# S of a strip in two halves, known blocks ahead of whole rows, and relu ahead of the degree factor in a graph convolution on one core

**Profiler page.** The page is one execution under the profiler, slowest core; times in us unless marked ns, Lnnn a source line. Parts: engine busy times, 40 slices in busy tenths (PEclk is TensorE's granted clock), DMA queues, the critical chain, the costliest instruction groups (busy, mean ns, idle before and its releaser), DMA issues.

```text
span 1041.6 us, 7237 instructions
## 1 busy us (share of the span) xinstructions
PE 932.1 (89%) x2304; PEld 422.2 (41%) x2304; DVE 542.2 (52%) x818; ACT 213.8 (21%) x336; POOL 150.4 (14%) x200
## 2 busy tenths in 40 slices
PE   0098498678889998999999999999999999999997
PEld 0043133233434443444444444444454444444444
DVE  4184396777587888687989997850010000000002
ACT  3613605243432223223320000000010000000001
POOL 2120120302030202023323331000010000000001
PEclk9999799889999999999999999999999999999999
DMA  9999999999999999999999888888898888889201
GB/s 381 422 422 421 419 422 419 421 419 420 411 418 420 420 420 384 418 421 420 404 370 409 306 310 299 310 303 317 314 328 321 302 320 307 322 309 314 103 30 61
DMA packets 54661, 363.36 MB, mean 349 GB/s; under 512 B 6416, under 2 KB 6416, under 8 KB 16736
## 3 DMA queue, kind: packets, MB, share of 16 engines
q1 hardware_dynamic: 50832, 350.51, 85.6%
q0 software_dynamic: 3792, 12.39, 3.1%
HBM read 358.68 MB, written 4.19 MB: 348 GB/s over the span
## 4 chain that ended last, share of the span: by engine, by line
PE 60%; DMA 19%; issue 12%; DVE 6%; POOL 2%; ACT 1%; SPq 1%; DVEq 0%; POOLq 0%
PE acc L716 58%; DMA slot<-adj 11%; DMA slot<-adj_t 7%; DVE halves L597 3%; DVE halves L601 1%; PE aux L746 1%; DVE S L605 1%; POOL slot L509 1%; PE aux L729 1%; DMA xg<-x 1%; POOL factor L540 1%; ACT slot L563 1%; SPq L482 1%; DVE stats L616 0%; DVE parked L668 0%
## 5 line engine op out<-in xcount | busy, mean ns | idle before, releaser
L716 PE MATMUL acc<-slot,S 128*128 128x512 f32 x2048 | 907.0, 602 | 82.7 <-ACT S L575 50.7
L716 PEld LDWEIGHTS acc<-slot,S 128*128 128x128 f32 x2048 | 390.6, 193 | 576.2 <-issue 521.4
L597 DVE TENSOR_TENSOR halves<-slot 128x1024 f32<-128x1024 f32 x178 | 218.6, 1228 | 81.8 <-DMA slot<-adj_t 75.1
L563 ACT ACTIVATE slot<-slot 128x1536 f32<-128x1536 f32 (+3 forms) x96 | 152.5, 1589 | 305.0 <-DMA slot<-adj 304.9
L686 DVE TENSOR_TENSOR halves<-acc,parked 128x512 f32<-128x512 f32 x14 | 9.7, 692 | 256.2 <-PE acc L716 250.2
L605 DVE TENSOR_TENSOR S<-S,halves 128x512 f32<-128x512 f32 x162 | 114.9, 709 | 5.5
L601 DVE TENSOR_TENSOR halves<-halves 128x512 f32<-128x512 f32 x162 | 114.3, 706 | 5.5
L582 ACT ACTIVATE aux<-aux,factor 128x128 f32<-128x128 f32 x60 | 16.7, 341 | 317.3 <-PE aux L746 317.3
L540 POOL TENSOR_TENSOR factor<-degree,minus_half 128x4 f32<-128x4 f32 x16 | 21.8, 1361 | 377.1 <-DVE degree L648 377.1
L509 POOL TENSOR_TENSOR slot<-slot,ident 128x128 f32<-128x128 f32 x64 | 60.2, 969 | 50.8 <-DVE halves L597 50.7
L575 ACT ACTIVATE S<-xg,bias,scale 128x128 f32<-128x128 f32 x64 | 26.3, 482 | 179.0 <-POOL bias L547 179.0
(11 more groups left out here) (35 smaller groups left out, 90.9 us busy)
## 6 DMA issues: line engine op xcount, KB each, us to landing
slot<-adj_t SPq DMA_DIRECT2D x256, 1024.0 KB, 8.0
slot<-adj SPq DMA_DIRECT2D x40, 1024.0 KB, 14.5
slot<-adj SPq DMA_DIRECT2D x44, 768.0 KB, 9.8
xg<-x POOLq DMA_DIRECT2D x17, 256.0 KB, 6.3
slot<-adj SPq DMA_DIRECT2D x8, 512.0 KB, 8.7
parked<-x POOLq DMA_DIRECT2D x14, 256.0 KB, 4.2
out<-parked POOLq DMA_DIRECT2D x13, 256.0 KB, 3.4
slot<-adj SPq DMA_DIRECT2D x4, 256.0 KB, 4.5
```

Of the source, the lines that this page charges most:

```text
L563: nc.scalar.activation(piece, piece, ACT.Copy, accum_out=far_sums[:, r.strip % 2, r.part, r.chunk:r.chunk + 1]).then_inc(far_summed, 1)
L597: nc.vector.tensor_tensor(out=halves[:], in0=slot[slots[n]][:, 0:2], in1=slot[slots[n]][:, 2:4], op=ALU.add).then_inc(halved, 1)
L716: last = nc.tensor.matmul(acc[s["bank"]][:], S[:, r.column, t, :], slot[slots[n]][:, t], start=k == s["begin"] and t == 0, stop=k == s["en ...
```

**Old kernel.**

| | before |
|---|---|
| time, median of 3 runs | 1044.29 us |
| profiled execution: time / span | 1043.34 / 1041.6 us |
| TensorE matmul busy | 932.1 us (89%) |
| of it the blocks, line 716 | 907.0 us, 2048 matmuls |
| VectorE / ScalarE / GpSimd busy | 542.2 / 213.8 / 150.4 us |
| moved by DMA, mean rate | 363.36 MB, 349 GB/s |
| first matmul of a block | 49.6 us after the start |
| mean granted clock of TensorE | 0.979 |

**Computes.**

```python
h = maximum((x - mean(x)) / sqrt(var(x) + 1e-5), 0)      # by row of x
A = adj + eye(8192)
d = sum(A, axis=1) ** -0.5
out = x + relu((d[:, None] * A * d[None, :]) @ (h @ W.T))
```

**Patch.** S of a strip is made in two parts of two quarters each (`PARTS`), each as soon as the far rows of its quarters are summed, and a block is multiplied in two halves, each when its part of S is ready. A column counts as known, so that its blocks are fetched by preference, only when the last part of its S is ready (`SOON = 0`; before, from the issue of its last load). Known blocks of the strip's own row go ahead of its far rows (`OWN_FIRST`). From strip 2 on, a run of blocks begins with at least two usable columns (`LEAST`), but one is enough for a strip that holds an accumulator (`HELD`). Relu of the normalised x is taken in place as soon as x is there, and S is a scaled copy of it; GpSimd's two multiplications for scale and bias go away, ScalarE has four more operations per strip. Three `US_` constants of the plan are changed.

```diff
-LEAST = (1,) * 17
+LEAST = (1, 1) + (2,) * 15
-SOON = 1
+SOON = 0
+HELD = 1
+OWN_FIRST = (1,) * 16
+PARTS = (2,) * 16
-US_MIX, US_DEGREE, US_SCALE, US_HIDDEN, US_EYE = 1.0, 0.3, 1.6, 1.8, 3.8
+US_MIX, US_DEGREE, US_SCALE, US_HIDDEN, US_EYE = 0.95, 0.3, 1.3, 1.8, 3.8
...
+            n = PARTS[g] if self.far_chunks[g] else 1
+            self.parts.append([range(p * SUB // n, (p + 1) * SUB // n) for p in range(n)])
...
-                    waiting.append((n, t + 0.1))
+                    waiting += [(n, t + 0.1, p) for p in range(len(self.parts[r.column]))]
...
-            return ready[b] is not None or SOON and not near_left[b] and not far_left[b]
+            return ready[b][-1] is not None or SOON and not near_left[b] and not far_left[b]
...
-                    if usable and ((kind, i) == run or len(usable) >= min(len(left), LEAST[g])):
+                    if usable and ((kind, i) == run or len(usable) >= min(len(left), 1 if HELD and i in holder else LEAST[g])):
...
-                    if g < G and far_left[g] and not (FAR_LAST[g] and fresh):
+                    own = [b for b in near_left[g] if known(b)] if g < G else []
+                    if g < G and far_left[g] and not (FAR_LAST[g] and (fresh or OWN_FIRST[g] and own)):
                         r = far_left[g][0]
+                    elif g < G and far_left[g] and OWN_FIRST[g] and own and not fresh:
+                        r = Load("first", g, own[0], 0, B)
...
-                    g = e[1]
-                    pool.wait_ge(degree_ready, g + 1)
-                    nc.gpsimd.tensor_tensor(out=factor[:, g, :], in0=degree[:], in1=minus_half[:],
+                    g, p = e[1]
+                    at = slice(plan.parts[g][p].start, plan.parts[g][p].stop)
+                    pool.wait_ge(degree_ready, degree_no[g, p])
+                    nc.gpsimd.tensor_tensor(out=factor[:, g, at], in0=degree[:, at], in1=minus_half[:, at],
                                             op=ALU.pow).then_inc(factor_ready, 1)
...
-                    nc.gpsimd.tensor_tensor(out=scale[:], in0=rstd[:], in1=factor[:, g, :], op=ALU.mult)
-                    nc.gpsimd.tensor_tensor(out=bias[:], in0=shift[:], in1=factor[:, g, :],
-                                            op=ALU.mult).then_inc(scale_ready, 1)
...
+                    g, p = e[1]
+                    act.wait_ge(factor_ready, scale_no[g, p])
+                    for s in plan.parts[g][p]:
+                        act.wait_ge(relu_done, SUB * g + s + 1)
+                        nc.scalar.activation(S[:, g, s, :], xg[:, s, :], ACT.Copy,
+                                             scale=factor[:, g, s:s + 1]).then_inc(s_ready, 1)
+                elif e[0] == "relu":
...
+                        nc.scalar.activation(xg[:, s, :], xg[:, s, :], ACT.Relu, bias=shift[:, s:s + 1],
+                                             scale=rstd[:, s:s + 1]).then_inc(relu_done, 1)
...
+                    part = plan.parts[r.column][p]
+                    for t in part:
                         pe.wait_ge(s_ready, SUB * r.column + t + 1)
                         last = nc.tensor.matmul(acc[s["bank"]][:], S[:, r.column, t, :], slot[slots[n]][:, t],
-                                                start=k == s["begin"] and t == 0, stop=k == s["end"] and t == SUB - 1)
+                                                start=k == s["begin"] and t == part[0], stop=k == s["end"] and t == part[-1])
```

More of the change, by code:

```diff
@@ L57, in __init__ @@
             far_left.append(row)
-        far_unsummed = [len(row) for row in far_left]
+        self.parts = []
+        for g in range(G):
+            n = PARTS[g] if self.far_chunks[g] else 1
+            self.parts.append([range(p * SUB // n, (p + 1) * SUB // n) for p in range(n)])
+        part_of = [[p for p, quarters in enumerate(self.parts[g]) for _ in quarters] for g in range(G)]
+        far_unsummed = [[len(quarters) * self.far_chunks[g] for quarters in self.parts[g]] for g in range(G)]
+        in_order = [(g, p) for g in range(G) for p in range(len(self.parts[g]))]
+        units_left = {}
+        rows_total = len(in_order)
         unsummed = [0] * G
-        rows_left = [G] * G
+        rows_left = [rows_total] * G
         self.loads, self.blocks, self.sessions, self.slots, self.parked_rows = [], [], [], [], []
         events, later = [], []
-        ready = [None] * G
+        ready = [[None] * len(self.parts[g]) for g in range(G)]
         begun = [False] * G
@@ L74, in __init__ @@
         t, step = US_START, 0.1
+        dve_jobs += [(t, 0.4, "far", (h, 0)) for h in range(2) if not far_left[h]]
         dma = t
@@ L78, in __init__ @@
         total_free = aux_free = 0.0
-        dve_jobs += [(t, 0.4, "far", h) for h in range(G) if not far_left[h] and h < 2]
-        mixed_at, far_at, degrees = {}, {}, 0
+        mixed_at, far_at, degrees, fars = {}, {}, 0, 0
         def put(at, *what):
@@ L114, in may @@
                 return aux_free <= t
-            if what == "scale":
-                return normal_at.get(arg, 1e9) <= t
+            if what == "hidden":
+                return normal_at.get(arg[0], 1e9) <= t
             if what == "far":
-                return degrees >= arg - 1
+                return in_order[fars] == arg and (arg[0] < 2 or degrees >= in_order.index((arg[0] - 1, 0)))
             return True
         def known(b):
-            return ready[b] is not None or SOON and not near_left[b] and not far_left[b]
+            return ready[b][-1] is not None or SOON and not near_left[b] and not far_left[b]
         def pick(jobs):
@@ L128, in pick @@
             return None
-        while len(self.blocks) < G * G or dve_jobs or act_jobs or pe_jobs or pool_jobs or holder:
+        while len(self.blocks) < G * rows_total or dve_jobs or act_jobs or pe_jobs or pool_jobs or holder:
             t += step
@@ L158, in __init__ @@
                     g += 1
-                ahead = len(units) + sum(known(self.loads[x[0]].column) for x in waiting) + sum(
+                ahead = len({x[0] for x in units} | {x[0] for x in waiting if known(self.loads[x[0]].column)}) + sum(
                     self.loads[n].block and known(self.loads[n].column) for _, n in flight)
@@ L191, in __init__ @@
                     self.loads.append(r)
+                    if r.block:
+                        units_left[n] = len(self.parts[r.column])
                     if r.kind == "first":
@@ L202, in __init__ @@
                     if what == "eye":
-                        waiting.append((arg, pool + 0.1))
+                        waiting += [(arg, pool + 0.1, p) for p in range(len(self.parts[self.loads[arg].column]))]
                     elif what == "scale":
-                        act_jobs.append((pool + US_LAG, US_HIDDEN, "hidden", arg))
+                        act_jobs.append((pool + US_LAG, US_HIDDEN * len(self.parts[arg[0]][arg[1]]) / SUB, "hidden", arg))
             if dve <= t:
@@ L217, in __init__ @@
                         far_at[arg] = dve
-                        if arg in mixed_at:
-                            dve_jobs.append((max(dve, mixed_at[arg]), US_DEGREE, "degree", arg))
+                        fars += 1
+                        if arg[0] in mixed_at:
+                            dve_jobs.append((max(dve, mixed_at[arg[0]]), US_DEGREE, "degree", arg))
                     elif what == "degree":
-                        aux_free = dve + 0.1
                         degrees += 1
-                        if arg + 2 < G and not self.far_chunks[arg + 2]:
-                            dve_jobs.append((dve, 0.4, "far", arg + 2))
+                        if arg[1] == len(self.parts[arg[0]]) - 1:
+                            aux_free = dve + 0.1
+                            if arg[0] + 2 < G and not self.far_chunks[arg[0] + 2]:
+                                dve_jobs.append((dve, 0.4, "far", (arg[0] + 2, 0)))
                         pool_jobs.append((dve + US_LAG, US_SCALE, "scale", arg))
@@ L227, in __init__ @@
                         put(dve, "spread", arg)
-                        normal_at[arg] = dve + 1.5
+                        act_jobs.append((dve + 2.2, US_HIDDEN, "relu", arg))
                     elif what == "merge" or what == "gather":
@@ L256, in __init__ @@
                         bank_free.append((act, s["bank"], s))
+                    elif what == "relu":
+                        normal_at[arg] = act
                     elif what == "hidden":
-                        hidden_at[arg] = act
-                        ready[arg] = act - took + 0.6
+                        if arg[1] == len(self.parts[arg[0]]) - 1:
+                            hidden_at[arg[0]] = act
+                        ready[arg[0]][arg[1]] = act - took + 0.6
                     elif what == "finish":
@@ L267, in __init__ @@
                     release(n, "sum", act)
[L268 to L273, removed]
+                    p = part_of[r.strip][r.part]
+                    far_unsummed[r.strip][p] -= 1
```

(78 more changed lines are left out.)

**Forecast.** TensorE was taken as the limit from about 300 us, so its early losses count. Gains of 12, 2, 2, 3 and 4 us sum to 23 us, less 3 us for full DMA: 1024 us, range 1006 to 1045 us.

**After the run.** Faster: a run takes 1.7% less time than it did.

The changed kernel takes 1026.71 us (median of 4 runs, 1024.55 to 1026.96) against 1043.86 us before: ratio 0.9833, 95% interval [0.9815, 0.9851], about 17 us faster. 1024 us was forecast.

A forecast was written before the change was run, and what follows sets the result against it.

The forecast's parts named there:

- TensorE is the limit at the end, and what it loses early counts: From about 300 us TensorE is busy nearly all the time, so its early losses lie on the path to the end.
- Half blocks shorten the later waits for S by 12 us: Half of up to four waiting blocks runs while other rows stream, taking about 12 us out of 21.5 us.
- The first wait shrinks by 2 us: Ahead of the first block, about 2 us less: only one block is there and all strip 0 rows must come.
- Two GpSimd operations off the path, 2 us: Two GpSimd operations, 0.72 us per strip, leave the path and count three or four times, 2 us.
- Fewer merge waits, 3 us: Fewer short runs may save 3 us of TensorE's waits for accumulators to be merged, 27.2 us in 18 waits.
- A better clock, 4 us: A busier TensorE gets perhaps 4 us from the granted clock, which costs 5 to 6 us per slow 50 us stretch.
- 3 us taken off because DMA is full: With DMA full at 420 GB/s, blocks cannot come sooner unless whole rows come later; 3 us off the gain.
- The feared other side: TensorE runs dry after each S and merges double, 18 more merge waits at 1.5 us: 1050 us; slower, chance 0.20.
- the total of 20 us: The whole forecast gain: terms summing to 23 us, less 3 us for full DMA, giving 1024 us.

**Why the prediction was right in its time and wrong in its reasons.**

The main cause of the 17 us is the order that the plan gives to the loads while DMA is full: blocks of adj, which TensorE multiplies, against far pieces, the whole rows read early for the degree factor only. Before, single blocks alternate with far pieces; after the change each kind comes in runs, and by 500 us 125 blocks have landed instead of 120, at the same rate. Five blocks at 3.46 us of TensorE each are 17 us. Two runs on the kernel before show that the order does it: with the accumulators planned free one sooner, which orders the work anew and has no halves of S, no runs of two columns and no early relu, it took 1026.3 us and landed the same 125 blocks; with the merges moved ahead and every load and block left in place it stayed at 1043.2 us with 120. A new plan moves the blocks on TensorE together with the loads, and no run parts these two.

How the order acts is shown less firmly. 41 of the 54 matmul records of lead at 500 us are there at 300 us, when the changed kernel and the kernel before have landed the same 66 blocks and 56 far pieces. What differs by then is which came first: the changed kernel takes far pieces first from 100 to 150 us, and S of strip 2 (512 rows of adj) is ready at 168.8 instead of 193.5 us. Only after 300 us does it load more blocks and fewer far pieces than before. The kernel with accumulators planned free sooner gets its lead with that S at 193.5 us as before, but with 70 blocks landed at 300 us. Neither the early S nor the share of far pieces was varied by itself, and that the halves of S also act through the order rests on the agreement of these counts. Why the plan alternates is read from its code and was not tested: when TensorE has no accumulator, five known blocks stay ahead and the next load is a far piece.

The points of the prediction, one by one:

- **TensorE is the limit at the end, and what it loses early counts.** Right. From 700 to 850 us it is busy all the time in both kernels, and the lead of 54 matmul records at 500 us becomes the gain.
- **Half blocks shorten the later waits for S by 12 us.** Wrong; this is the step that failed. The waits for S behind the first one grew from 21.5 to 29.2 us. With S in one part again the kernel took 1030.6 us, only 4 us more, though it waits 45.4 us there; and the kernel with accumulators planned free sooner waits 50.1 us there (79.3 - 29.2) and is as fast as the changed one. Halves do bring a gain, 1028.8 us without runs of two columns against 1046.9 us without either, but not one that these waits measure, and runs of two columns bring nearly as much without them.
- **The first wait shrinks by 2 us, since all rows of strip 0 must still come.** Undersized: half a block needs S of two quarters of strip 0 only, and the first one starts at 33.8 instead of 49.6 us, and at 100 us the kernel leads by 18 matmul records, about 8 us. But at 150 us it is 9 records behind, since far pieces then go ahead of blocks. The kernel with S in one part again, which starts at the old time, is 4 us slower than the changed one.
- **Two GpSimd operations off the path, 2 us.** It agrees: with relu ahead alone (and two constants of the plan changed with it) the kernel took 1041.6 us, 1.6 to 4.2 us less.
- **Fewer merge waits, 3 us.** They fell by 26.8 us, nine times as much, and yet the wait was not what cost the time: removed alone, by moving the merges, it was worth under 2 us (1043.2 us, ratio 0.9984 to 1.0007).
- **A better clock, 4 us.** Wrong. The granted clock over the first 500 us is 0.96 before and 0.95 after, with TensorE busier.
- **3 us taken off because DMA is full and blocks come sooner only if whole rows come later.** Here the main cause was seen and booked as a discount. Full DMA does not dampen the gain; what it carries first is the gain, and from 100 to 150 us it is the whole rows that come sooner. The traces of the kernel before and of the changed one move 416 and 418 GB/s over the first 500 us. The Trainium skill, in "Perfetto Trace Analysis" under "Roofline", puts the 16 DMA engines of a core at about 435 GB/s together; these traces are near that.

The feared other side, more merges and TensorE dry after each S, showed in part. Merges did not double, 59 against 58, and more of them did no harm: the kernel with accumulators planned free sooner makes 107 and took 1026.3 us, the changed kernel with runs allowed from one column again makes 97 and took 1028.8 us. But the later fetch of known blocks together with own blocks first costs 5 us where halves and runs of two columns are missing (1046.9 against 1041.6 us). That the total of 20 us came near the measured 17 us was luck: terms without ground, 12 and 4 us, made up for the one that was missing, the order of the loads.

The Trainium skill, in "Perfetto Trace Analysis" under "Optimization Strategy", advises to find the gaps on the engine in question, see which semaphore each waits on, and make that dependency complete sooner. Here that was done for all merge waits ahead of blocks and gave less than 2 us of 27; the measurement decides.

**What to carry to other kernels.**

When an engine starves in a stage where DMA is full, look at what DMA carries first, work for now against work that makes later work usable, and count landings at several times in the stage, before adding up waits by name: a wait removed alone may only change its name. In a kernel whose order is planned on the host, a small rule, here when an accumulator is given up, can set the order of all loads; look at the list of issues of both kernels side by side. And two parts of a change that each bring nearly the whole gain alone should be tested alone and both away, or each will be credited with it.

**What the runs showed of the hardware.**

Over its first 500 us the changed kernel moved 418 GB/s on one core, and 418 to 423 GB/s in most slices of 26 us there. A wait by name was no price: the kernel with accumulators planned free sooner waits 79.3 us for S, the most of the eight, and takes 1026.3 us; the kernel before waits 50.7 us and is over 17 us slower.
